# The sparse attention stage of an audio tower: new order, bf16 row moves, GpSimd normalisation

## The diff under test

- The scores' bias row: K is spread over the partitions by four 128x128 fp32 matmuls with the identity as moving operand, in place of one 128x512 fp32 matmul of ones with a diagonal matrix that DVE built. DVE and ACT read the result in PSUM; DVE's copy of it is gone.
- Q and K are summed from rows that are not yet normalised, and multiplied by the token's factor afterwards (128x4 operations). The normalisation of the 128x512 rows goes to GpSimd, which also splits them into three bf16 parts (five 128x512 operations for each lane).
- The sum over softmax rows waits for one tile of 128 tokens at a time, no longer for all four. The importances of a lane's own tokens come from four transposes on PE, no longer from a product with the identity and a reduction on DVE. For lane 1, ACT copies the importances out of PSUM.
- `perm` is bf16; rows are picked by 24 bf16 matmuls for each lane (8 fp32 matmuls before), the transposes of `perm` are bf16. ACT copies the picked rows, which DVE did before.
- The recurrence's results go through 6 single banks of 3 states each, no longer 3 pairs of banks.
- DVE splits the rows to be put back into three bf16 parts (four operations on 128x128), and PE puts them back by 24 bf16 matmuls of 64 columns for each lane (8 fp32 matmuls before).

```diff
@@ tensor engine, sparse
-                pe.matmul(ps[:, 0:512], W("ones"), L.att[:, 0, :], start=True, stop=True).then_inc(*pair.fill(st, n, "kb"))
+                for t in range(NT):
+                    mm = pe.matmul(ps[:, t * P:(t + 1) * P], L.small[:, 1, t, 0:1].broadcast_to([P, P]), W("ident"), start=True, stop=True)
+                mm.then_inc(*pair.fill(st, n, "kb"))
...
-                pe.wait_ge(*pe_req.at(st, n, "recip"))
                 for t in range(NT):
-                    mm = pe.matmul(ps[:, 0:512], L.att[:, 1, t * P:(t + 1) * P], L.hid[:, t, :], start=t == 0, stop=t == NT - 1)
+                    pe.wait_ge(*pe_req.at(st, n, ("recip", t)))
+                    mm = pe.matmul(ps, L.small[:, 4, t, 1:2].broadcast_to([P, P]), L.hid[:, t, :], start=t == 0, stop=t == NT - 1)
                 mm.then_inc(*pair.fill(st, n, "imp"))
-                yield
+                pe.wait_ge(*pair.read(st, n, "imp"))
+                ps = pair.take_one(pe, st, n, "mine")
+                for t in range(NT):
+                    mm = pe.transpose(ps[:, t * P:(t + 1) * P], L.att[:, 3, t * P:(t + 1) * P], W("ident"))
+                mm.then_inc(*pair.fill(st, n, "mine"))
+                yield
+                pe.wait_ge(*xp_split.at(n))
                 pe.wait_ge(*pe_req.at(st, n, "perm"))
...
-                        mm = pe.matmul(ps[0:m, c * 512:c * 512 + EXP], pv[:, t, c * P:c * P + m], L.hid[:, 6, t * P:(t + 1) * P],
-                                       start=t == 0, stop=t == NT - 1)
+                        for k in range(3):
+                            mm = pe.matmul(ps[0:m, c * EXP:c * EXP + EXP], pv[:, t, c * P:c * P + m], L.xp_part[k][:, t * P:(t + 1) * P],
+                                           start=t == 0 and k == 0, stop=t == NT - 1 and k == 2)
...
                 for t in range(NT):
-                    pe.matmul(ps[:, t * 64:(t + 1) * 64], L.hid[:, 4, t * P:(t + 1) * P], L.att[:, 1, 0:64], start=True, stop=False)
-                    mm = pe.matmul(ps[:, t * 64:(t + 1) * 64], L.hid[0:TAIL, 5, t * P:(t + 1) * P], L.att[0:TAIL, 1, 64:128],
-                                   start=False, stop=True)
+                    for c, m in ((0, P), (1, TAIL)):
+                        for k in range(3):
+                            mm = pe.matmul(ps[:, t * 64:(t + 1) * 64], L.perm_t[0:m, 512 * c + t * P:512 * c + (t + 1) * P],
+                                           L.xo_part[k][0:m, 64 * c:64 * c + 64], start=c == 0 and k == 0, stop=c == 1 and k == 2)
@@ scalar engine, sparse
-                i.then_inc(*act_rsp.inc(st, n, "soft"))
-                yield
+                    i.then_inc(*act_rsp.inc(st, n, ("soft", t)))
+                act.nop().then_inc(*pair.free(st, n, "kb"))
+                yield
+                if n:
+                    act.wait_ge(*pair.filled(st, n, "imp"))
+                    copy(L.att[:, 3, :], pair.view_one(st, n, "imp"), scale=1.0 / TOK).then_inc(*pair.free(st, n, "imp"))
+                yield
+                act.wait_ge(*pair.filled(st, n, "xs"))
+                ps = pair.view_one(st, n, "xs")
+                copy(L.hid[:, 7, 0:P], ps[:, 0:P])
+                copy(L.hid[0:TAIL, 7, P:2 * P], ps[0:TAIL, P:2 * P]).then_inc(*pair.free(st, n, "xs"))
@@ GpSimd, after the two powers of the sparse stage
+            def split_selected(L):
+                xp = L.hid[:, 6, :]
+                by_token = xp.rearrange("p (t e) -> p t e", t=NT)
+                pool.wait_ge(*xp_used.at(L.n))
+                pool.wait_ge(*rstd_ready.at("sparse", L.n, "norm"))
+                step(pool.tensor_tensor(by_token, by_token, L.stat[:, 3, 0:NT].unsqueeze(2).broadcast_to([P, NT, EXP]), ALU.mult))
+                step(pool.tensor_copy(L.xp_part[0], xp))
+                step(pool.tensor_tensor(xp, xp, L.xp_part[0], ALU.subtract))
+                step(pool.tensor_copy(L.xp_part[1], xp))
+                pool.tensor_tensor(L.xp_part[2], xp, L.xp_part[1], ALU.subtract).then_inc(*xp_split.inc(L.n))
@@ vector engine, sparse
-                dve.wait_ge(*rstd_ready.at(st, n, "norm"))
-                yield from stride(dve.tensor_tensor(xp, xp, bcast(L.stat[:, 3, 0:NT], [P, NT, EXP]), ALU.mult))
...
-                finish(dve, dve.tensor_tensor(diag, ident, S[:, 1, :, 0:1].broadcast_to([P, NT, P]), ALU.mult), pe_req, st, n, "kdiag")
+                dve.nop().then_inc(*xp_used.inc(n))
+                dve.wait_ge(*rstd_ready.at(st, n, "norm"))
...
-                finish(dve, dve.tensor_copy(L.att[:, 2, :], pair.view(st, n, "kb")[:, 0:512]), pair, st, n, "kb")
...
-                dve.wait_ge(*act_rsp.at(st, n, "soft"))
-                yield from stride(dve.reciprocal(S[:, 4, :, 1:2], S[:, 4, :, 0:1]))
-                finish(dve, dve.tensor_copy(recip, S[:, 4, :, 1:2].broadcast_to([P, NT, P])), pe_req, st, n, "recip")
+                for t in range(NT):
+                    dve.wait_ge(*act_rsp.at(st, n, ("soft", t)))
+                    dve.reciprocal(S[:, 4, t, 1:2], S[:, 4, t, 0:1]).then_inc(*pe_req.inc(st, n, ("recip", t)))
...
-                step(dve.tensor_tensor(diag, imp.rearrange("p (t e) -> p t e", t=NT), ident, ALU.mult))
-                step(dve.tensor_reduce(S[:, 5, :, 0:1], diag, AX.X, ALU.add))
+                mine = pair.view_one(st, n, "mine").rearrange("p (t c) -> p t c", t=NT)[:, :, 0:1]
+                finish(dve, dve.tensor_copy(S[:, 5, :, 0:1], mine), pair, st, n, "mine")
...
-                step(dve.tensor_copy(L.hid[0:TAIL, 7, P:2 * P], ps[0:TAIL, 512:512 + P]))
-                finish(dve, dve.tensor_copy(L.hid[:, 7, 0:P], ps[:, 0:P]), pair, st, n, "xs")
...
-                dve.nop().then_inc(*pe_req.inc(st, n, "xo"))
+                xo, left = L.att[:, 1, 0:P], L.att[:, 2, 128:256]
+                yield from stride(dve.tensor_copy(L.xo_part[0], xo))
+                yield from stride(dve.tensor_tensor(left, xo, L.xo_part[0], ALU.subtract))
+                yield from stride(dve.tensor_copy(L.xo_part[1], left))
+                dve.tensor_tensor(L.xo_part[2], left, L.xo_part[1], ALU.subtract).then_inc(*pe_req.inc(st, n, "xo"))
```

More of the change, by code:

```diff
@@ L362, in __init__ @@
                 self.m3 = part(5120, NT * 65).rearrange("p (t d) -> p t d", t=NT)
-                self.perm = prob_t[:, 1024 * n:1024 * n + NT * 160].rearrange("p (t r) -> p t r", t=NT)
+                self.perm = prob_t[:, 1024 * n:1024 * n + NT * 80].bitcast(BF16).rearrange("p (t r) -> p t r", t=NT)
+                self.perm_t = part(2048, 512, BF16)
+                self.xp_part = [part(a, 256, BF16) for a in (2560, 2816, 4864)]
+                self.xo_part = [part(4736 + 32 * a, 64, BF16) for a in (0, 2)] + [part(5120, 64, BF16)]
                 self.xt = [self.xt0[:, :, :]] + [rows[:, 768 * k:768 * k + 768].bitcast(BF16).rearrange("p (a c) -> p a c", a=3)
@@ L418, in audio_tower @@
         part1_ready = signal("part1_ready")
+        xp_used = signal("xp_used")
+        xp_split = signal("xp_split")
         part1_copied = signal("part1_copied")
@@ L696, in sparse @@
                 pe.wait_ge(*pe_req.at(st, n, "kdiag"))
-                ps = pair.take(pe, st, n, "kb")
-                pe.matmul(ps[:, 0:512], W("ones"), L.att[:, 0, :], start=True, stop=True).then_inc(*pair.fill(st, n, "kb"))
+                ps = pair.take_one(pe, st, n, "kb")
+                for t in range(NT):
+                    mm = pe.matmul(ps[:, t * P:(t + 1) * P], L.small[:, 1, t, 0:1].broadcast_to([P, P]), W("ident"), start=True, stop=True)
+                mm.then_inc(*pair.fill(st, n, "kb"))
                 yield
-                pe.wait_ge(*pe_req.at(st, n, "recip"))
-                ps = pair.take(pe, st, n, "imp")
+                ps = pair.take_one(pe, st, n, "imp")
                 for t in range(NT):
-                    mm = pe.matmul(ps[:, 0:512], L.att[:, 1, t * P:(t + 1) * P], L.hid[:, t, :], start=t == 0, stop=t == NT - 1)
+                    pe.wait_ge(*pe_req.at(st, n, ("recip", t)))
+                    mm = pe.matmul(ps, L.small[:, 4, t, 1:2].broadcast_to([P, P]), L.hid[:, t, :], start=t == 0, stop=t == NT - 1)
                 mm.then_inc(*pair.fill(st, n, "imp"))
+                pe.wait_ge(*pair.read(st, n, "imp"))
[3 more added lines that the diff above has]
+                mm.then_inc(*pair.fill(st, n, "mine"))
                 yield
+                pe.wait_ge(*xp_split.at(n))
                 pe.wait_ge(*pe_req.at(st, n, "perm"))
-                ps = pair.take(pe, st, n, "xs")
+                ps = pair.take_one(pe, st, n, "xs")
                 pv = L.perm
@@ L715, in sparse @@
                 mm.then_inc(*pair.fill(st, n, "xs"))
-                ps = pair.take(pe, st, n, "pt")
+                ps = pair.take_one(pe, st, n, "pt").bitcast(BF16)
                 for c, m in ((0, P), (1, TAIL)):
                     for t in range(NT):
-                        mm = pe.transpose(ps[0:m, c * 512 + t * P:c * 512 + (t + 1) * P], pv[:, t, c * P:c * P + m], W("ident"))
```

(81 more changed lines are left out.)

## What the kernel has to compute

```python
xn = jnp.tanh(alpha * x) * dyt_w + dyt_b
xp = xn @ w_in.T + b_in                                  # 512 tokens x 128
xpn = xp / jnp.maximum(jnp.linalg.norm(xp, axis=-1, keepdims=True), 1e-12)
Q = xpn @ w_q.T + b_q                                    # one number for each token
K = xpn @ w_k.T + b_k
aw = softmax(jnp.einsum('blk,bmk->blm', Q, K), axis=-1)  # 512 x 512
imp = aw.mean(axis=1)
_, topk_idx = jax.lax.top_k(imp, 153)                    # in order of importance
x_sparse = jnp.take_along_axis(xpn, topk_idx[:, :, None], axis=1)
# causal convolution of 4 taps and a linear recurrence with 16 states along the 153 rows
x_proc = scan(conv(x_sparse)) @ w_out.T + b_out
out = zeros.at[topk_idx].set(x_proc) + residual
```

## The kernel as it stood

| what | before |
|---|---|
| median of 3 executions | 6195.26 us (6192.36 to 6197.36) |
| the profiled execution, its time | 6193.28 us |
| its span | 6191.2 us |
| its mean granted TensorE clock | 0.813 of full |
| PE / DVE / ACT / POOL busy | 73% / 58% / 35% / 11% of the span |
| sparse stage of the first turn, from the projected rows on | 298.2 to 392.1 us |
| PE / DVE busy in 300 to 340 us | 12.38 / 25.16 us |
| PE / DVE busy in 340 to 360 us | 14.95 / 12.14 us |
| PE / DVE busy in 360 to 380 us | 17.58 / 12.70 us |
| granted clock in 350 to 365 us | 0.50 |

### Profiler output for the unedited kernel

How to read it: one execution, slowest core, us unless ns; L and a number is a source line. 1 busy time by engine, 2 the same in 40 slices (tenths; PEclk the granted TensorE clock), 3 DMA queues, 4 the chain that set the end, 5 groups by cost and what they waited for, 6 DMA issues and landing times.

```text
span 6191.2 us, 70112 instructions
## 1 busy us (share of the span) xinstructions
PE 4537.7 (73%) x26128; PEld 2094.2 (34%) x26240; DVE 3566.3 (58%) x9069; ACT 2168.1 (35%) x3823; POOL 658.7 (11%) x698
## 2 busy tenths in 40 slices
PE   1867777778777687676786767867778677885777
PEld 0233332333323333233332333332333333333343
DVE  5655556555566555665556555656456555565655
ACT  1524235232442334332343323424234242352423
POOL 4200021000300003000030000300003000030000
PEclk9968788778887788877897868978789787896878
DMA  4000000000000000000000000000000000000000
GB/s 83 1 0 1 1 8 1 1 1 1 8 1 1 1 1 8 1 1 1 1 8 1 1 1 1 8 1 1 1 1 8 0 1 1 1 8 0 1 1 2
DMA packets 51320, 25.25 MB, mean 4 GB/s; under 512 B 45451, under 2 KB 49803, under 8 KB 50827
## 3 DMA queue, kind: packets, MB, share of 16 engines
q1 hardware_dynamic: 50955, 20.44, 1.6%
HBM read 16.02 MB, written 4.42 MB: 3 GB/s over the span
## 4 chain that ended last, share of the span: by engine, by line
PE 66%; DVE 23%; ACT 5%; issue 4%; DMA 1%; POOL 1%; SPq 0%; DVEq 0%
PE pair L629 8%; PE pair L601 7%; PE heads_bank L652 7%; PE pair L443 4%; PE pair L442 4%; PE pair L444 4%; PE pair L536 3%; DVE mc_t L1543 3%; PE heads_bank L851 2%; PE pair L889 2%; PE pair L730 2%; PE heads_bank L971 2%; PE pair L770 2%; PE turned_bank L629 2%; PE heads_bank L853 1%
## 5 line engine op out<-in xcount | busy, mean ns | idle before, releaser
L1543 DVE TENSOR_REDUCE mc_t<-pair 128x1 f32<-128x512 f32 (+3 forms) x1552 | 954.1, 658 | 365.6 <-PE pair L601 242.2
L1037 ACT ACTIVATE prob_t<-pair 128x512 f32<-128x512 f32 (+3 forms) x1528 | 800.0, 574 | 725.9 <-PE pair L629 396.3
L601 PE MATMUL pair<-arena 32*128 32x512 f32 (+3 forms) x3104 | 1003.8, 657 | 15.4 <-DVE prod L1900 14.6
L629 PE MATMUL pair<-q_t,arena 32*128 32x512 f32 (+3 forms) x3056 | 943.5, 619 | 0.0
L1247 POOL TENSOR_TENSOR stat<-stat,minus_half 128x4 f32<-128x4 f32 x208 | 220.6, 1063 | 5280.8 <-DVE stat L1488 5179.8
L536 PE MATMUL pair<-identb,arena 128*128 128x128 bf16 x1728 | 207.1, 308 | 667.9 <-ACT arena L1018 647.4
L652 PE MATMUL heads_bank<-prob_t,arena 128*9 128x512 f32 (+4 forms) x3584 | 455.3, 580 | 22.4 <-ACT prob_t L1037 16.8
L1682 DVE TENSOR_TENSOR arena<-arena,pair 128x1024 f32<-128x1024 f32 (+1 forms) x304 | 348.0, 1188 | 196.7 <-PE pair L770 195.4
L443 PE MATMUL pair<-xt,w_ab 128*128 128x512 bf16 (+2 forms) x1040 | 432.4, 416 | 15.3 <-issue 14.4
L444 PE MATMUL pair<-xt,w_ca 128*128 128x512 bf16 (+1 forms) x1016 | 418.5, 412 | 0.0
L1018 ACT ACTIVATE arena<-arena 128x512 bf16<-128x512 bf16 x144 | 90.7, 630 | 913.1 <-DVE arena L1501 913.1
(11 more groups left out here) (341 smaller groups left out, 7524.0 us busy)
## 6 DMA issues: line engine op xcount, KB each, us to landing
ahead<-in_x SPq DMA_DIRECT2D x18, 384.0 KB, 3.6
prob_t<-in_split SPq DMA_DIRECT2D x6, 512.0 KB, 3.5
skew<-prob_t SPq DMA_DIRECT2D x1, 2264.0 KB, 26.4
whole<-in_whole SPq DMA_DIRECT2D x1, 2099.0 KB, 7.8
out<-rows SPq DMA_DIRECT2D x16, 128.0 KB, 2.0
scan_t<-skew SPq DMA_DIRECT2D x1, 1224.0 KB, 6.5
rope<-in_whole SPq DMA_DIRECT2D x8, 64.0 KB, 2.8
prob_t<-in_split SPq DMA_DIRECT2D x16, 32.0 KB, 2.2
```

Of the source, the lines that this page charges most:

```text
L601: mm = pe.matmul(ps[:, 0:cols], q[strip(h), it * P:(it + 1) * P], k[strip(h), 0:cols], start=True, stop=st != "causal")
L629: mm = pe.matmul(ps[:, c0:512], k[strip(h), jt * P:(jt + 1) * P], q[strip(h), c0:512], start=True, stop=st != "causal")
L1037: act.activation(pb, ps, ACT.Exp, scale=0.25 if st == "causal" else 1.0).then_inc(*pair.free(st, i, "e", jt, h))
L1543: dve.tensor_reduce(neg, ps, AX.X, ALU.max, negate=True).then_inc(*pair.free(st, i, "m", it, h))
```

## Expected

The sparse stage was taken as bound by latency, a chain passing between DVE, PE and ACT. Its end 16 to 22 us earlier, likeliest 19, over 8 turns gave 152 us less: 6043 us, between 5995 and 6110.

## Measured

Faster: a run takes 3.5% less time than it did.

The kernel after the change takes 5980.27 us as the median (5975.32 to 5981.18), the kernel before 6194.38 us (6192.36 to 6197.36) beside it. The ratio is 0.9653, with a 95% interval of 0.9638 to 0.9667: 214 us less, 26.8 us for each of the 8 turns.

What follows compares the result with a forecast made beforehand.

Steps and rivals of the forecast that it cites:

- The earlier start: Sparse stage, lane 0: with ACT copying the picked rows, the recurrence can begin near 336 us, some 14 us earlier.
- given back: Behind lane 0's ranking: part of the 14 us is lost, since DVE still ranks lane 1 first; no size given.
- The forecast of 19 us: Whole sparse stage, each turn: it ends 16 to 22 us earlier, likeliest 19.
- the picking of rows: Picking on PE: 24 bf16 matmuls in steps near 0.11 us are about 1 us shorter a lane.
- The front part: Sparse stage up to the importances: lane 0's importances, read at 330.56 us, come about 9 us earlier.
- The overlap: Front part: row sums on PE run under ACT's exponentials instead of behind them, about 5 us more.
- The removed passes: Front part: DVE loses wide normalisation, diagonal and copy, gains small operations; about 4 us for both lanes.
- The feared reversal: GpSimd's operations several times slower beside busy DVE, PE waiting for the split: about 6275 us; chance of slower 0.04.
- Putting back in bf16: Putting rows back: from about 5 us a lane to under 3, less 1 us of DVE splitting; about 3 us in all.

## Review

### Why the prediction was right in direction and too small

**The main cause.** A turn of the loop works on two clips, lane 0 and lane 1. TensorE's recurrence for lane 0 no longer waits for VectorE to rank lane 1 and then copy lane 0's picked rows, and TensorE, which no longer idles there, runs it at full clock. With the two copies put back on VectorE in the new kernel, it took 6084.6 us in place of 5980.3: 104 of the 214 us. About half of these are the clock: with TensorE kept busy in the gap by repeated transposes, at the same start of the recurrence, the time fell by 54 us to 6030.2. The other way round, moving only these copies in the old kernel gave 83 us (6111.7 in place of 6194.5).

**The earlier start was sized rightly.** The prediction said that the recurrence would begin some 14 us earlier in each turn. It began 14.0 us earlier (38.5 against 52.5 us into the stage).

**The step that failed: the recurrence and what follows it were taken at their old lengths, and part of the earlier start was to be given back, "since DVE still ranks lane 1 before it takes up lane 0's recurrence, and lane 1's part follows in the old order".** (DVE is VectorE.) The forecast of 19 us was made up of the 14 us, about 1 us a lane in the picking of rows, and about 3 us in putting rows back; it had no term for the recurrence itself. The stage ended 27.4 us earlier. From one mark to the next these are: 14.0 us at the start of lane 0's recurrence, 4.7 us within it, 3.7 us from its end to the start of lane 1's, nothing within lane 1's (-0.1), and 5.1 us behind it. Nothing was given back, because VectorE's ranking of lane 1 also ended about 9 us earlier, and because VectorE had not been the last to be ready in the old kernel: there it waited 5.03 us for lane 0's first results, at the lower clock, and in the new one it meets finished results and never waits for lane 0's.

The missing term is the clock. The trace of the kernel before showed the recurrence at 0.50 of full clock for 15 us behind a gap of 4.79 us, and the prediction took its length from there. In the first turn it took 8.5 us in place of 13.7, the first 2 us of it still at the lower clock. Lane 1's picking behind it took 1.6 us in place of 3.9; of these 2.3 us about 1.1 belong to the bf16 matmuls (lane 0's picking, at 0.50 in both kernels, took 2.8 in place of 3.9 us, as the forecast of 1 us a lane had it) and the other 1.2 to the clock.

**The front part was right in kind and somewhat too large.** Forecast: importances read about 9 us earlier, 4 of them from removed VectorE passes and 5 from the row sums running under the softmax; measured 7.0. The overlap is real and gave more than forecast: with the sums held back behind the softmax, the new kernel read the importances 5.9 us later and took 6030.3 us, 50 us more. The removed passes gave far less: ScalarE's softmax started 1.2 us earlier (18.9 against 20.0 us into the stage). VectorE's operations on 128x4 elements that were added or moved ran while GpSimd split the rows, and are slow there; timeline of the stage in the new kernel:

```profile
312.28 1.04 POOL L1325 TENSOR_TENSOR arena<-arena,stat 128x512 f32<-128x512 f32 x1 [1.89 <-DVEq L1763]
312.66 0.76 DVE L1767 TENSOR_TENSOR rows<-rows,stat 128x4 f32<-128x4 f32 x2
...
314.06 1.19 DVE L1767 TENSOR_TENSOR rows<-rows,stat 128x4 f32<-128x4 f32 x2
314.07 1.16 POOL L1327 TENSOR_TENSOR arena<-arena 128x512 f32<-128x512 f32 x1
...
322.02 0.35 DVE L1776 TENSOR_SCALAR rows<-rows 128x4 f32<-128x4 f32 x2
```

A pair takes 0.76 to 1.19 us beside GpSimd, and 0.29 to 0.35 us once it is done; the four pairs come to 3.5 us where 1.3 would do, and a fifth pair (L1775) took 0.98 us. That is 2.8 us too many, as much as the removed passes fell short of the 4 us. Taken one by one, three of these operations took 0.68, 0.64 and 1.07 us, and each ended 0.02 to 0.03 us after the GpSimd operation beside it.

The Trainium skill, page "SBUF — State Buffer", section "SBUF: two separate sides", says that VectorE, when an operation has two SBUF inputs or is in a mode that uses two ports, and GpSimd lock a shared pair of ports for a whole instruction, and that the other engine blocks. These ends agree with that, but no run here took GpSimd's work away to show it.

**The feared reversal did not come.** The prediction's way to a slower kernel was that TensorE would wait for GpSimd's splitting. GpSimd's five operations took 4.9 us a lane, and both lanes' rows were split at about 322 us, where the 0/1 matrix that picks lane 0's rows was ready at 338.5: TensorE never waited for the split.

**Putting back in bf16** was forecast at about 3 us a turn. With the rows put back in fp32 the new kernel took 6003.7 us, 23 us or 2.9 us a turn more: as forecast. Behind lane 1's recurrence the stage shortened by 5.1 us in all; where the other 2 us come from was not tested.

**What stays open.** The three parts that were undone one at a time add up to 104 + 50 + 23 = 178 of 214 us. The other 36 us, and how far the parts overlap, were not taken apart: picking in bf16, fewer VectorE passes, single banks and the normalisation on GpSimd have no run of their own.

What exactly the granted clock follows also stays open. The Trainium skill, page "TensorE: Matmul & The Clock Gate", section "What's actually happening", says that TensorE's clock stands at 1.2 GHz by default and that activity releases 2.4 GHz. The windows here agree in that only 0.50 and 1.00 are granted, with mixtures where a stretch spans a change. But being busy was not enough in the old kernel: TensorE worked there without idle time from 350.57 us to beyond 369 us, and 0.50 was granted up to 369. Nor was filling its gap: the full clock fell again about 2 us into the recurrence in seven of eight turns, and the time stayed at 6194.0 us.

### What to carry to other kernels

When two lanes share an in-order engine, look for the small copy that stands in its queue behind the other lane's long work, and give it to an engine that idles: here two copies of 0.3 us each decided 83 to 104 us. A gap that such a wait opens in front of TensorE work is to be priced with the clock that follows it, and not by its own length alone; read the granted clock of the work behind the gap, and price that work at both levels. Undo each part in the new kernel as well as doing it alone in the old one, since the same edit was worth 83 us in one and 104 us in the other.

### What the runs showed that was not expected

- A filling of about the same length had opposite results: 4.6 us of repeated bf16 transposes, with 0.96 us of idle time left, kept the full clock for the whole recurrence and saved 54 us; 4.4 us of repeated fp32 transposes, with 2.09 us left, kept it for about 2 us in seven of eight turns and saved nothing. The two differ in the kernel around them too, so which difference decides is open.
- The full clock was granted where it was of no use: in the kernel before, the windows show 0.84 on average in 345 to 350 us, where TensorE was busy for 0.78 us of 5, and 0.50 in the 15 us behind, where it was busy for 14.43.
- The stage's gain and the turn's are not the same number. With the copies alone, 12.9 us in the stage were 10.2 us in the turn; with the gap filled in the old kernel, 2.4 us were 0.
- VectorE's operations on 128x4 elements took two to four times as long beside GpSimd's wide ones (0.76 to 1.19 us a pair against 0.29 to 0.35). The one that adds a bias to Q or K took 219 to 226 ns in all 32 cases of the kernel before, and 217 to 644 ns in the new one.
